# Squares of the residual on ScalarE, next group's transforms ahead, third group ranked in its stage, plain f32 expert tiles

**Profile.** How to read it: one execution, slowest core, us unless ns; L and a number is a source line. 1 busy time by engine, 2 the same in 40 slices (tenths; PEclk the granted TensorE clock), 3 DMA queues, 4 the chain that set the end, 5 groups by cost and what they waited for, 6 DMA issues and landing times.

```text
span 249.7 us, 6030 instructions
## 1 busy us (share of the span) xinstructions
PE 226.2 (91%) x1696; PEld 194.9 (78%) x1697; DVE 157.5 (63%) x632; ACT 161.3 (65%) x560; POOL 156.4 (63%) x177
## 2 busy tenths in 40 slices
PE   8879889899889998999999999999999999990791
PEld 8857778698785665888888878898989899880791
DVE  2877786596869897444444466776766644179034
ACT  5466733946792665777777777777777777790053
POOL 5597464677437777777777771177777777777000
PEclk9999858979985999999999999999999999996598
DMA  6999995111401244444444495333333331153655
GB/s 159 388 363 385 392 442 220 46 54 53 125 18 59 88 138 131 134 140 137 137 137 137 137 90 160 84 95 95 95 95 95 95 95 55 53 152 116 198 171 150
DMA packets 40873, 36.89 MB, mean 148 GB/s; under 512 B 8355, under 2 KB 37027, under 8 KB 40470
## 3 DMA queue, kind: packets, MB, share of 16 engines
q1 hardware_dynamic: 36528, 27.76, 36.1%
q0 software_dynamic: 4320, 8.89, 11.5%
q10 hardware_dynamic: 6, 0.01, 0.0%
HBM read 18.81 MB, written 17.83 MB: 147 GB/s over the span
## 4 chain that ended last, share of the span: by engine, by line
PE 69%; DVE 10%; ACT 8%; POOL 5%; issue 3%; DMA 3%; POOLq 0%; SPq 0%; DVEq 0%
PE pair L1908 15%; PE pair L1817 7%; PE pair L1818 7%; PE pair L1819 7%; PE pair L1902 7%; POOL yo L645 4%; PE pair L1714 4%; PE pair L1796 3%; PE pair L1661 3%; ACT squares L684 3%; PE pair L1727 2%; PE pair L1824 2%; PE pair L1768 2%; DMA x<-in_query 2%; DVE xn L1053 2%
## 5 line engine op out<-in xcount | busy, mean ns | idle before, releaser
L602 POOL DMA_INDIRECT xg<-xn,slots x64 | 62.6, 978 | 29.4 <-issue 17.4
L1908 PEld LDWEIGHTS pair<-w,hidt 128*128 128x128 f32 x348 | 50.2, 190 | 15.2 <-issue 10.0
L1908 PE MATMUL pair<-w,hidt 128*128 x348 | 54.9, 280 | 0.2 <-issue 0.2
L739 ACT ACTIVATE gate<-pair 128x256 f32<-128x256 f32 x87 | 33.4, 383 | 24.6 <-PE pair L1819 18.0
L1164 DVE TENSOR_TENSOR hid<-pair,gate 128x256 f32<-128x256 f32 x87 | 36.6, 421 | 16.6 <-ACT gate L739 16.2
L645 POOL DMA_INDIRECT yo<-fill,out_rows x39 | 37.9, 971 | 11.9 <-issue 9.5
L628 POOL DMA_INDIRECT yab<-yg,slots x32 | 30.3, 948 | 20.0 <-issue 20.0
L1159 DVE TENSOR_TENSOR xl<-pair,xh 128x128 fp32r<-128x128 f32 x76 | 22.1, 291 | 30.4 <-ACT xh L730 30.2
L1661 PE MATMUL pair<-ones 128*128 128x128 bf16 x433 | 32.2, 245 | 9.4 <-DMA yo<-fill,out_rows 8.0
L1661 PEld LDWEIGHTS pair<-ones 128*128 128x128 bf16 x433 | 30.5, 112 | 9.8 <-DMA yo<-fill,out_rows 8.1
L1817 PE MATMUL pair<-w13h,xh 128*128 x76 | 36.6, 482 | 0.6 <-DVE xl L1159 0.6
(11 more groups left out here) (203 smaller groups left out, 393.0 us busy)
## 6 DMA issues: line engine op xcount, KB each, us to landing
xe<-xg SPq DMA_DIRECT2D x22, 256.0 KB
xg<-zero SPq DMA_DIRECT2D x6, 512.0 KB, 9.2
yg<-ye SPq DMA_DIRECT2D x12, 256.0 KB
xg<-fill SPq DMA_DIRECT2D x1, 2600.0 KB, 15.6
w<-in_w SPq DMA_DIRECT2D x1, 2048.0 KB, 13.3
yab<-yo SPq DMA_DIRECT2D x4, 512.0 KB, 5.6
out_x<-x SPq DMA_DIRECT2D x7, 256.0 KB
x<-in_query SPq DMA_DIRECT2D x3, 512.0 KB, 11.6
```

What stands on the lines that cost most here:

```text
L602: pool.indirect_dma_start(out=xg[r], out_offset=bass.IndirectOffsetOnAxis(ap=slots[:, i, k:k + 1], axis=0), in_=xn2[:, k, 0:W if r == NB - ...
L739: nc.scalar.activation(gate[:, k % 2, :], pb[2 + k % 2][:, 0:F], ACT.Silu).then_inc(s_silu, 1)
L1908: ins = T.matmul(pb[6 + k % 2][:, 0:D], hidt[:, k % 2, c * P:(c + 1) * P], w2[:, bass.ds(col + c * D, D)], start=(c == 0), stop=(c == FC - 1))
```

**Old kernel.**

| what | before |
|---|---|
| median of 3 runs | 249.59 us |
| the profiled execution | 251.6 us, span 249.7 us |
| PE busy | 226.2 us (91%) |
| VectorE / ScalarE / GpSimd busy | 157.5 / 161.3 / 156.4 us |
| scatters into `xg` (L602), GpSimd | 64, 62.6 us busy |
| gathers of `yg` (L628), GpSimd | 32, 30.3 us busy |
| scatters into `yo` (L645), GpSimd | 39, 37.9 us busy |
| first f32 gate-up product (L1824) starts | 75.0 us |
| last down product (L1908) | 212.2 us |
| last-ended scatter into `yo` is followed by 2.35 us of DMA from | 229.82 us |

**Task.**

```python
# x: (8, 512, 128) float32
def attn(query):                                  # D = 128, H = 16 heads of 8, M = 64 frequencies kept of S = 512
    q, k, v = split(query @ w_qkv.T + b_qkv)      # heads: (b, h, s, 8)
    q_fft = dft(q)[:, :, :M] * freq_q             # the same for k and v
    scores = sum(real(q_fft * conj(k_fft)), axis=-1, keepdims=True)
    attn = softmax(scores, axis=2)                # over the 512 frequencies, zeros beyond M
    out = real(inverse_dft(attn * v_fft))
    return out @ w_out.T + b_out
def ffn(x):                                       # 4096 tokens, 8 experts, 2 chosen for each
    top_vals, top_idx = top_k(x @ router_w, 2)
    combine = softmax(top_vals) spread to the experts
    gate, up = silu(x @ w1[e]), x @ w3[e]         # 128 -> 256
    return sum over e of combine[e] * ((gate * up) @ w2[e])
x = x + layernorm(attn(layernorm(x)))
x = x + layernorm(ffn(layernorm(x)))
```

**Change tried.**

- The second normalisation's variance no longer comes from VectorE's `bn_stats` of `x1`. ScalarE sums squares of `x1 - mean`, with the mean of the input rows (`neg1`), which the change to the residual leaves as it was.
- PE does the transforms of group f+1 before the attention of group f, and the projections in the gaps of that stage. GpSimd normalises all rows of groups 2 and 3, ahead; the inputs of those groups are loaded earlier and `w13` later.
- Group 2 is ranked in its own stage instead of together with group 3.
- The high and low parts of `w13` and of the token tiles are gone: all 87 tiles take the one f32 product.
- Some second normalisations and weight copies change engine or place.

```diff
-        w13h = sb("w13h", [P, E * 2 * F], F32R)
-        w13l = sb("w13l", [P, E * 2 * F], F32R)
...
+            tokens_in(2)
             sp.dma_start(back[:], back_in).then_inc(s_back, 16)
-            sp.dma_start(w13[:], w13_in).then_inc(s_w13, 16)
-            tokens_in(2)
+            tokens_in(3)
...
             zeros(1)
+            sp.dma_start(w13[:], w13_in).then_inc(s_w13, 16)
...
-            high_of_w13(0)
-            high_of_w13(1)
-            pool.wait_ge(s_of, 1)
-            low_of_w13(0)
-            low_of_w13(1)
-            high_of_w13(2)
-            low_of_w13(2)
-            for c in range(POOL_LOW, SPLITS):
-                high_of_w13(c)
             norm1(2, 0, TG)
-            norm1(NG - 1, 0, TS)
+            norm1(NG - 1, 0, TG)
...
+            def squares3(m, first, end):
+
+                act.wait_ge(s_neg1, min(m, 2) + 1)
+                for t in range(first, end):
+                    n = m * TG + t
+                    act.wait_ge(s_x1, n + 1)
+                    nc.scalar.activation(squares_x[:, t, :], x[:, n, :], ACT.Square, bias=neg1[:, n:n + 1],
+                                         accum_out=var3[:, t:t + 1]).then_inc(s_var3, 1)
...
-            def x1_moments(m, t):
-                hold(s_x1, m * TG + t + 1)
-                V.bn_stats(st3[:, t, :], row(x, m * TG + t)).then_inc(s_st3, 1)
...
             def gate_up(j, k, col):
 
-
-                pe.wait_ge(s_xl, j + 1 - WHOLE)
-                out_, c = pb[2 + k % 2][:], k % 2
-                hi, lo = w13h[:, bass.ds(col, 2 * F)], w13l[:, bass.ds(col, 2 * F)]
-                T.matmul(out_, xh[:, c, :], hi, start=True, stop=False)
-                T.matmul(out_, xh[:, c, :], lo, start=False, stop=False)
-                T.matmul(out_, xl[:, c, :], hi, start=False, stop=True).then_inc(s_gu, 1)
-
-            def gate_up_whole(j, k, col):
-
-                pe.wait_ge(s_xh, j + 1)
+                pe.wait_ge(s_xw, j + 1)
                 T.matmul(pb[2 + k % 2][:], xw[:, k % 2, :], w13[:, bass.ds(col, 2 * F)], start=True, stop=True).then_inc(s_gu, 1)
...
             for f in (1, 2):
-                if f == 2:
-                    scores(f)
-                    keep_busy(WAIT_LOGITS, pb[5])
-                x_logits(f, 0, TS)
+                transform(f + 1, 0, False)
+                transform(f + 1, 1, True)
+                x_logits(f, 0, TG, pb[5])
+                attention(f)
                 z_bias(f)
-                attention(f)
-                keep_busy(WAIT_SPREAD, pb[5])
+                biases(f + 1)
                 turned_of(f)
-                keep_busy(WAIT_TURN, pb[5])
+                projection(f + 1, 0)
                 spectra_out(f)
-                transform(f + 1, 0)
-                transform(f + 1, 1)
                 sums(f - 1, route_[:, 64:64 + E * BT[f - 1]], route_[:, 64 + E * MOST:64 + E * (MOST + BT[f - 1])])
-                pe.wait_ge(s_zs, f + 1)
-                x_logits(f, TS, TG)
-                biases(f + 1)
-                projection(f + 1, 0)
                 projection(f + 1, 1)
                 tokens_out(f, 0)
                 tokens_out(f, 1)
-                y_logits(f)
-            scores(3)
+                y_logits(f, pb[0])
+                scores(f + 1)
```

More of the change, by code:

```diff
@@ L442, in build @@
         TOP, RT = 11, 10
-        RANKED = (0, 1), (1, 2), (2, NG)
         ROOT_SEED, ROOT_STEPS = 0x5F3759DF, 3
-        BY_ACT = TG + TS
-        LAST_RANK = NB - 1
+        ACT_ROWS = (4, 5, 6, 7, 8, 9)
+        VECTOR_ROWS = tuple(k for k in range(NT) if k not in ACT_ROWS)
+        FILL = LT * 2 // 5, LT * 4 // 5, LT
         block = ctx.enter_context(nc.Block())
@@ L559, in bias_parts, with filled @@
                 nc.gpsimd.tensor_tensor(b_parts[:], b_parts[:], b_pick[:, 2, :], ALU.add).then_inc(s_bsum, 1)
+            def filled(n, first, end):
+                nc.gpsimd.memset(fill[:, first:end, :], 0.0).then_inc(s_fillz, 1)
+            filled(0, 0, FILL[0])
             bias_parts()
[L562 to L572, removed]
+            filled(2, FILL[1], FILL[2])
             def norm1(f, first, end):
-                pool.wait_ge(s_nm1, min(f + 1, 3))
+                pool.wait_ge(s_nm1, min(f, 2) + 1)
                 for t in range(first, end):
@@ L725, in z_out, with first_wholes @@
                 nc.scalar.activation(zs[:].rearrange("p q z -> p (q z)"), z_, ACT.Copy).then_inc(s_zs, 1)
-            def high(j, k):
-                act.wait_ge(s_xt, j + 1)
-                nc.scalar.activation(xh[:, k % 2, :], pb[k % 2][:, 0:P], ACT.Copy).then_inc(s_xh, 1)
             def whole(j, k):
                 act.wait_ge(s_xt, j + 1)
-                nc.scalar.activation(xw[:, k % 2, :], pb[k % 2][:, 0:P], ACT.Copy).then_inc(s_xh, 1)
+                nc.scalar.activation(xw[:, k % 2, :], pb[k % 2][:, 0:P], ACT.Copy).then_inc(s_xw, 1)
+            def first_wholes():
+                act.wait_ge(s_xt, 2)
+                for k in range(2):
+                    nc.scalar.activation(xw[:, k, :], pb[0][:, k * P:(k + 1) * P], ACT.Copy).then_inc(s_xw, 1)
             def silu(j, k):
@@ L780, in _ @@
             exponents(1)
+            spectrum(2)
+            squares3(0, 0, 4)
+            of_out(1)
+            squares3(0, 4, 6)
+            z_out(1)
+            squares3(0, 6, TG)
             load_table(ACT.Sqrt)
[L782 to L786, removed]
             deviations3(0)
[L788 to L789 removed]
             squares2(1, 0)
[L791 removed]
             squares2(1, 1)
@@ L795, in _ @@
             exponents(2)
-            norm3(0, TS, TG)
+            spectrum(3)
+            norm3(0, 4, 6)
+            squares3(1, 0, 4)
             of_out(2)
+            squares3(1, 4, 6)
+            norm3(0, 6, TG)
             z_out(2)
+            squares3(1, 6, TG)
             load_table(ACT.Sqrt)
             deviations3(1)
-            spectrum(3)
             squares2(2, 0)
@@ L809, in _ @@
             nc.scalar.activation(e2[:, 0:EARLY_TILES], gap[:, 0:EARLY_TILES], ACT.Exp, scale=-1.0).then_inc(s_e2, 1)
-            load_table(ACT.Sqrt)
[L811 to L816, removed]
+            norm3(1, 0, 2)
+            squares3(2, 0, 4)
+            of_out(3)
+            squares3(2, 4, 6)
+            z_out(3)
+            squares3(2, 6, TG)
+            load_table(ACT.Sqrt)
+            deviations3(2)
             squares2(3, 0)
@@ L844, in late_tile_out, with tile_step @@
                 nc.scalar.activation(at, pb[6 + k % 2][:, 0:D], ACT.Copy).then_inc(s_ye, 1)
-            def tile_step(j, k, turn, late=False, last=False, first=False):
+            def tile_step(j, k, turn, late=False, last=False):
                 if not (last and k + 1 >= END):
                     hidden_out(j + 1, k + 1)
-                if first and k + AHEAD + 1 < WHOLE:
+                if not (last and k + AHEAD + 1 >= END):
                     whole(j + AHEAD + 1, k + AHEAD + 1)
-                elif not (last and k + AHEAD + 1 >= END):
-                    high(j + AHEAD + 1, k + AHEAD + 1)
                 if not (last and k + AHEAD >= END):
@@ L864, in _ @@
             silu(2, 2)
+            squares3(3, 6, TG)
             for k in range(STEP):
-                tile_step(k, k, 0, first=True)
+                tile_step(k, k, 0)
             with act.Fori(1, LAST) as turn:
@@ L939, in moments, with stats1 @@
                 V.tensor_tensor(var_, sq, m2, ALU.add).then_inc(s_var_, 1)
[L941 to L949, removed]
+            def stats1(g, first=0, end=TG):
+                if g > 0 and first == 0:
+                    hold(s_x[g], 16)
+                for t in range(first, end):
+                    if g == 0 and t == 0:
+                        hold(s_x_half, 16)
+                    if g == 0 and t == TS:
+                        hold(s_x[0], 16)
+                    n = g * TG + t
+                    V.bn_stats(st1[:, n, :], x[:, n, :]).then_inc(s_st1, 1)
             def moments1(first, end, n):
@@ L1034, in gaps @@
             def gaps(k):
-                first, end = RANKED[k]
                 dve.wait_ge(s_lead, k + 1)
-                dve.wait_ge(s_r3, end)
-                V.tensor_tensor(gap[:, first * TG:end * TG], lead[:, 0:(end - first) * TG], r3[:, first * TG:end * TG],
-                                ALU.mult).then_inc(s_gap, 1)
-            def low_of_w13(c):
-                part = slice(c * E * 2 * F // SPLITS, (c + 1) * E * 2 * F // SPLITS)
-                dve.wait_ge(s_w13h, c + 1)
-                V.tensor_tensor(w13l[:, part], w13[:, part], w13h[:, part].bitcast(F32), ALU.subtract).then_inc(s_w13lv, 1)
+                dve.wait_ge(s_r3, k + 1)
+                V.tensor_tensor(gap[:, group(k)], lead[:, place(k)], r3[:, group(k)], ALU.mult).then_inc(s_gap, 1)
             def norm3(b, first, end):
@@ L1165, in hidden @@
                                 ALU.mult).then_inc(s_h, 1)
-            def ranked(k):
-                first, end = RANKED[k]
```

(121 more changed lines are left out.)

335 lines of the change are left out of this document (147 added, 188 removed).

**Outcome.** Run time went down by 1.1%.

The changed kernel takes 247.8 us (median of 20 runs) against 251.31 us for the kernel before in its 20 runs beside it: ratio 0.9885, 95% interval 0.9858 to 0.9912. Some executions of either kernel fall into a slower state at a lower granted clock, and each ratio here compares the others alone, so it can differ a little from the quotient of the medians. The profiled execution took 249.34 us, span 247.2 us, so it is one of its longer ones.

The account below looks back on a forecast made before the run. The prediction took GpSimd's gapless queue behind tile 47's store to bound the end. From 249.6 us it took 7.5 for the earlier start and added a net 1 from the first tile on: 243 us, range 237.5 to 250.

Parts of the forecast that it names:

- Only what moves tile 47 moves the end: End of the kernel: GpSimd's second-batch gathers start once tile 47 is stored, run without a gap; sums and stores take 18 us.
- The first tile starts 7.5 us earlier: Stages before the tiles: the first tile, at 75.0 us before, was to start 7.5 us earlier.
- The second group's stage: PE waited there for rows from GpSimd, busy splitting weights, then transformed at half clock; 5 us was to come off.
- The stage after it: The next stage was to lose transform and logits from its path behind the attention, 2.5 us.
- The first batch's scatters: GpSimd's scatters, taken to end at 68.0, were to come 6 to 7 us forward without weight splits, with an earlier deviation.
- ScalarE's sums of squares: Before the tiles: 24 sums at about 0.27 us each were to give back some of the earlier start.
- The first turn gives 5 us: First 11 tiles: VectorE loses five weight splits, eight statistics and eight normalisations, so 23 us should become about 18.
- 37 f32 tiles cost 5.9 us: Tiles ahead of tile 47: an f32 tile takes 0.97 us against 0.81 with three products, 37 x 0.16 = +5.9 us.
- The way named to the other side: ScalarE's squares or VectorE's later spread hold the stages, the start stays at 75: 252 us; slower was given 0.14.

**Why the prediction was right in its direction and too large.**

The forecast was 243 us, 2.6% faster; the change brought 1.15% (interval 0.9 to 1.4).

**The main cause of the outcome.** Two effects work against each other. The f32 gate-up product alone, put into the kernel before, made it 2.4% slower (1.0238, 1.0173 to 1.0304). Everything else in the change outweighs that: leaving out the splitting of the weights took that kernel to 1.0108, and all the rest together (the order of the stages, the moved statistics, the loads, the ranking of group 2) to 0.9885; no run takes the parts of that rest asunder. From the other side, the changed kernel with three products from tile 11 on, all reading the same unsplit weights, so without the splitting work, ran at 0.9649 (0.9535 to 0.9764). So of a gain of about 3.5% the f32 tiles took back about 2.4%, by either way. The second way is loose: its interval is 1.1% to each side, and the spans of the two traces differ by 1.5%.

One part is open. The mean granted clock of TensorE was 0.941 to 0.984 in the changed kernel's 20 executions, median 0.97, and 0.927 to 0.965, median 0.95, in 27 executions of the kernel before. Among its tiles PE had its full clock in both; the difference lies in the stages, the first tiles and the tail. No run shows how much of the gain is the clock's, nor what in the change brought the higher clock.

**"Only what moves tile 47 moves the end": right, but for the tail.** From GpSimd's first gather of the second batch to its last scatter 68.4 us passed before and 68.2 us after the change, in every traced run between 68.1 and 68.5. The tail behind it was taken as fixed; it fell from 19.9 to 18.9 us. Before, the 48 filler products ahead of the late sums ran at half clock, took 5.14 us and were what the sums waited for; in the changed kernel they took 2.85 us, and the data came last. In the traced experiments this tail took 18.8 to 20.8 us, over 20 us where the filler took 5.2 to 5.3 us. What decided the clock there isn't shown.

**"The first tile starts 7.5 us earlier": the step that failed most.** The first gate-up product went from 75.0 to 71.5 us, the first SiLU came 3.6 us earlier. That is one execution of each kernel. With the first group's router logits moved back the changed kernel took the same time (247.97 us), and its traced first SiLU came 5.6 us earlier than before, so 3.6 to 5.6 us is what was measured. In 50 to 71 us that execution had a granted clock of 0.95, the changed kernel's profile 0.80. The terms of the 7.5 us, one by one:

- The second group's stage was given 5 us and shortened by more: from the token products of group 0 to those of group 1 it took 19.8 us before and 13.0 after (3.3 us of the gain had been lost ahead of it, where group 0's token products came later). But the reason named, GpSimd busy with splitting weights, was wrong. GpSimd had ended its first splits at 27.5 us and stood idle 6.1 us before it normalised at 33.61; with the f32 tiles and the splits taken out of the kernel before, it still began at 33.28 us, after 16 us of idling for VectorE's shifts. What made the rows ready at 23.5 us in the changed kernel is that VectorE, which takes the statistics of groups 2 and 3 earlier there, had their shifts done at 23.4 us instead of 33.5.
- The stage after it was given 2.5 us; from group 1's token products to group 2's it took 15.5 us before and 14.7 after. Nothing was forecast for the first and the last stage, and both gave time back: group 0's token products start 3.3 us later, and the last stage (group 2's to group 3's token products) takes 13.4 us instead of 10.1. Part of that goes with the granted clock: between attention and token products eight centring products took 2.08 us at half clock, and 1.05 us at full clock just after, and the same stage took 11.8 us in the execution with the clock at 0.95. By group 3's token products only 0.95 us of the gain was left, and the hand-over to the tiles (9.5 to 6.8 us from there to the first SiLU), which was in no term, makes up the rest of the 3.6. Ahead of ScalarE's copy of the first turned tiles stood two normalisations, a table load and two weight copies, 3.2 us together; the change moved them away.
- The first batch's scatters were to come 6 to 7 us earlier. They started at 43.55 us instead of 42.55, and the sixteenth ended at 64.0 instead of 63.8. The 68.0 us given as the end of the first batch was a misreading: the two scatters that ended last there belonged to the second batch. The first tile came earlier although these scatters did not.

ScalarE's sums of squares were taken at 0.27 us and cost 0.39 us each. With them left out, the changed kernel ran at 0.9863 (0.9812 to 0.9914) against 0.9885: a difference within the intervals, so they are no large part of it.

**"The first turn gives 5 us": mis-sized.** The 23 us forecast from fit only a count of twelve tiles: the chain of waits shows its first three-product tile at 98.19 us, 23.2 us after tile 0, but that is tile 12, and tile 11's product started at 95.77. From SiLU to SiLU those tiles took 19.7 us before and 18.7 after, 1.0 us. With f32 tiles in the kernel before, dropping the splits alone gave the same 1.0 us (19.9 to 18.9), so nothing is left for the statistics and normalisations that VectorE lost. PE's own floor is 11 f32 tiles at 1.63 us, 17.9 us, so there were never 5 us to be had.

**"37 f32 tiles cost 5.9 us": too large by the tile, and near the mark by the whole through luck.** The 0.16 us were the difference of two chosen tiles. The three-product tiles are not all alike: in the kernel before they took 1.564 us on average from tile 11 to 47, in the changed kernel with three products 1.513, against 1.632 for f32 tiles. So the cost to tile 47 was 2.5 us. Another 0.8 us passed between tile 47 and the gathers that wait for its store, so the traced price to the gathers is a little over 3 us. With f32 tiles alone the kernel before lost 2.4%, which is close to 5.9 us; but its trace has 3.4 us of loss at the gathers and 4.1 us at the end, and the rest is the tail and the spread between executions, neither of them in the forecast's reckoning.

The sum as forecast: -7.5 for the start, -5 and +5.9 behind it. As measured in the traces: -3.6, -1.0, +2.5, +0.8, and -1.2 for scatters and tail, -2.5 us of span. Forecasting the gain of the front from two places in the chain of waits, without asking what the other stages would do, made it twice too large. The way named to the other side, in which ScalarE's squares or VectorE's later spread hold the stages as long as before and the start stays at 75 us, didn't come: the first tile started at 71.5.

**What to carry to other kernels.**

When a change reorders a pipeline of stages, lay the start of the same instruction in every stage side by side, and forecast each interval: here one stage gained 6.7 us, and one two places on gave 3.3 back. Take a period as the mean over many iterations, not as the difference of two timeline rows (0.067 us here, not 0.16). And before moving work into an engine's idle time, look at what its neighbour does then: 8 us of casts and subtractions on GpSimd stopped VectorE for 7.2 us.

**What the runs showed of the hardware.**

- **GpSimd and VectorE.** While GpSimd ran eight casts and three subtractions back to back between SBUF tiles, a VectorE comparison with both inputs in SBUF, 0.22 us elsewhere, lasted 7.23 us and ended with the last of them. The longest of the eleven took under 1.3 us. Instructions of VectorE that ran beside the first casts (0.34 us for one with a PSUM input) kept their time. So that block lasted over many instructions, not over one. It isn't always so: beside five casts in the kernel before, two small VectorE instructions of this kind took 0.48 and 0.52 us (0.17 without casts beside them), one after the other, while the casts went on.
- **f32 and float32r.** At 2.4 GHz, from the transpose ahead of it to the product behind it, one 128x512 f32 product took 0.97 us and three float32r products 0.81 us. The f32 tiles ran evenly at 1.63 us; the float32r tiles at 1.48 us in their regular ones and 1.51 to 1.56 us on average, and in the kernel before the weight load of the down product stood idle 13 times in 36 tiles, 4.2 us in all, with nothing in the trace that it waited for.
- **The clock and the filler.** The same 48 filler products of 128 bf16 columns took 2.85 us after 3.4 us of idle time in one execution, 5.30 us after 3.5 us of it in another (the changed kernel without its sums of squares), and 5.14 us after 8.0 us in the kernel before. Idle time alone doesn't tell here which of its two levels PE is granted.
